# Grouped-query layers of a four-layer cross-attention kernel: other slots for the key, value and output pieces, another order of GpSimd's work

**Profile.** One profiled execution on the slowest core, in us unless ns is written; L12 is line 12 of the kernel. 1 busy time (PEld: TensorE's weight loads), 2 busy tenths in 40 slices (PEclk: granted clock), 3 DMA queues, 4 the chain that ended last, 5 costly groups with the idle time before them and its releaser, 6 DMA issues. The chain is left out here.

```text
span 3437.8 us, 51997 instructions
## 1 busy us (share of the span) xinstructions
PE 3062.2 (89%) x18252; PEld 2783.8 (81%) x18252; DVE 1861.1 (54%) x4413; ACT 1671.6 (49%) x4130; POOL 964.2 (28%) x737
## 2 busy tenths in 40 slices
PE   4579998999678887889999999989999999999699
PEld 4478887888567775779899998988898999999597
DVE  5368787887545555544454545554545444454531
ACT  2367777777524443344444444433444444444250
POOL 0123333232111110223344343431343344344200
PEclk7689999999889998999999999999999999999799
DMA  7633232221232332754444434337434444343111
GB/s 270 175 93 93 76 92 75 76 79 53 61 87 66 81 89 69 210 142 104 104 104 103 116 89 116 96 98 193 121 93 114 95 104 112 91 104 75 37 46 55
DMA packets 283495, 348.69 MB, mean 101 GB/s; under 512 B 170700, under 2 KB 200568, under 8 KB 283264
## 3 DMA queue, kind: packets, MB, share of 16 engines
q1 hardware_dynamic: 283264, 345.68, 38.3%
HBM read 253.55 MB, written 68.08 MB: 94 GB/s over the span
## 5 line engine op out<-in xcount | busy, mean ns | idle before, releaser
L2569 DVE TENSOR_TENSOR wide_pc_l<-wide_C,wide_pc_h 128x448 fp32r<-128x448 f32 x256 | 159.6, 624 | 367.7 <-ACT wide_pc_h L2215 367.4
L861 DVE CUSTOM_DVE_ANT_0 gqa_probs<-gqa_S,gqa_mask 112x375 f32<-112x375 f32 x512 | 276.8, 541 | 140.5 <-PE gqa_S L702 137.0
L2355 PE MATMUL wide_A<-wide_ctx_h,wide_wk_l 128*128 128x376 f32 x1024 | 348.0, 340 | 4.6 <-DVE wide_wk_l L2530 4.6
L2355 PE MATMUL wide_A<-wide_ctx_l,wide_wk_h 128*128 128x376 f32 x1024 | 344.8, 337 | 0.0
L2355 PE MATMUL wide_A<-wide_ctx_h,wide_wk_h 128*128 128x376 f32 x1024 | 344.1, 336 | 0.0
L2543 DVE SCALAR_TENSOR_TENSOR wide_k_l<-wide_A,wide_vecs,wide_k_h 128x375 fp32r<-128x375 f32 x256 | 155.5, 607 | 333.1 <-ACT wide_k_h L2184 332.9
L579 ACT ACTIVATE gqa_probs<-gqa_probs,gqa_neg_max 112x375 f32<-112x375 f32 x512 | 309.4, 604 | 17.0 <-DVE gqa_neg_max L861 16.9
L710 PEld LDWEIGHTS gqa_T<-ident,gqa_probs 112*125 112x125 f32 x1536 | 236.0, 195 | 98.5 <-ACT gqa_probs L579 63.1
L710 PE MATMUL gqa_T<-ident,gqa_probs 112*125 112x112 f32 x1536 | 268.3, 285 | 52.3 <-ACT gqa_probs L579 34.4
L2341 PE MATMUL wide_C<-wide_pt_h,wide_nat_l 125*128 125x448 f32 x768 | 286.8, 373 | 29.7 <-DVE wide_pc_l L2569 27.0
L568 ACT ACTIVATE gqa_pt_h<-gqa_T 125x336 fp32r<-125x336 f32 x512 | 230.0, 449 | 151.6 <-PE gqa_T L710 149.2
(11 more groups left out here) (331 smaller groups left out, 8398.5 us busy)
## 6 DMA issues: line engine op xcount, KB each, us to landing
wide_ctx_raw<-ctx_transposed SPq DMA_DIRECT2D x64, 752.0 KB, 5.0
wide_nat_raw<-in_ctx SPq DMA_DIRECT2D x64, 750.0 KB
wide_q<-wide_queries SPq DMA_DIRECT2D x64, 448.0 KB, 13.9
wide_queries<-wide_pt_h SPq DMA_DIRECT2D x64, 224.0 KB, 2.9
wide_queries<-wide_pt_l SPq DMA_DIRECT2D x64, 224.0 KB, 3.6
wide_o<-wide_appended SPq DMA_DIRECT2D x64, 224.0 KB, 6.8
gqa_ctx_raw<-ctx_transposed SPq DMA_DIRECT2D x16, 752.0 KB, 4.4
L_k_s<-L_k_h SPq DMA_DIRECT2D x64, 188.0 KB, 4.3
```

Source lines behind the costliest of these rows:

```text
L861: vec.tensor_tensor_reduce(probs[:, H % PROBS, :], Sb[H % 2][0:L, 0:S], mask[:, n % 2, :], -1.0, FLT_MAX, ALU.add, ALU.min, neg_max[:, h:h ...
L2355: last = pe.matmul(A[t % 2][:, 0:KEYS], l[:, c, cols], r[:, c, :], start=c == 0 and k == 0, stop=c == DC - 1 and k == 2)
L2569: vec.tensor_tensor(w_pc_l[:, c, :, cols], C[c % 2][:, 0:4 * L].rearrange("p (j l) -> p j l", j=4), w_pc_h[:, c, :, cols], ALU.subtract).t ...
```

**Timings so far.**

| what | us |
|---|---|
| time before, median of 3 (3440.35 to 3448.9) | 3444.75 |
| the profiled execution's own time | 3439.98 |
| its span, at a mean granted TensorE clock of 0.948 | 3437.8 |
| scores of the grouped layers: first and last start | 151.9 and 904.0 |
| TensorE idle there before the turn of probabilities L710, for ScalarE's exponents L579 | 34.4, 11 times, longest 14.0 |
| TensorE idle before L710, for VectorE's low parts L868 | 15.9, 45 times |
| ScalarE idle before L622, for the load of Wo | 33.5, 3 times, longest 13.5 |
| VectorE: one maximum L861, one low part L868 | 0.541 and 0.501 |

**Task.**

```python
def _gqa_forward(hidden_state, encoder_hidden_state, encoder_attention_mask, Wq, bq, Wk, bk, Wv, bv, Wo, bo, gamma, beta):
    q = hidden_state @ Wq + bq
    k = encoder_hidden_state @ Wk + bk
    v = encoder_hidden_state @ Wv + bv
    q = q.reshape(b, l, KVH, GROUPS, HD).transpose(0, 2, 3, 1, 4)
    k = k.reshape(b, s, KVH, HD).transpose(0, 2, 1, 3)
    v = v.reshape(b, s, KVH, HD).transpose(0, 2, 1, 3)
    scores = jnp.einsum('bkgld,bksd->bkgls', q, k) * scale
    scores = scores + encoder_attention_mask[:, :, None, :, :]
    attn = jax.nn.softmax(scores, axis=-1)
    out = jnp.einsum('bkgls,bksd->bkgld', attn, v)
    out = out.transpose(0, 3, 1, 2, 4).reshape(b, l, H)
    out = out @ Wo + bo
    x = out + hidden_state
    mu = jnp.mean(x, axis=-1, keepdims=True)
    var = jnp.var(x, axis=-1, keepdims=True)
    return (x - mu) * jax.lax.rsqrt(var + EPS) * gamma + beta
```

**Patch.** TensorE: the key pieces go from slots 9 to 14 to slots 5 to 10; the nine value pieces, one per slot from 20 to 28, go to slots 20, 20, 21, 23, 24, 24, 26, 28, 28; the twelve output pieces are spread to slot 25, and the first half's pieces signal of their own when they are read (`half_read`); queries that began in slot 1 begin in slot 0, and odd ones use bank R. ScalarE and VectorE take the keys in slots 11 and 12 instead of 15 and 16. VectorE takes the output in slots 27 to 29, and its `norm` moves from slot 27 to slot 3 of the step after. GpSimd: the first context part of a step and the seven value heads are split at the end of the step before the last; `new_row` no longer stands between them and `repeat(n, 1)`; `power` and `new_row` now follow the three other context parts and the last value head.

```diff
--- before.py
+++ after.py
@@ -312,29 +312,29 @@
         mask_landed = [sem(f"mask_landed{u}") for u in range(2)]
         ctx_landed, ctx_hi, ctx_lo = (sem(n) for n in ("ctx_landed", "ctx_hi", "ctx_lo"))
         (s_ready, max_ready, exp_done, pt_ready, pt_hi, pt_lo, o_ready, recip_made, inverse, turned_inv, spread_made, scaled, o_hi, o_lo,
-         out_ready, y_made, stat_made, moment_made, var_ready, rstd_ready, normed, with_gamma, row_made) = (
+         half_read, out_ready, y_made, stat_made, moment_made, var_ready, rstd_ready, normed, with_gamma, row_made) = (
              sem(n) for n in (
                  "s_ready", "max_ready", "exp_done", "pt_ready", "pt_hi", "pt_lo", "o_ready", "recip_made", "inverse", "turned_inv",
-                 "spread_made", "scaled", "o_hi", "o_lo", "out_ready", "y_made", "stat_made", "moment_made", "var_ready",
+                 "spread_made", "scaled", "o_hi", "o_lo", "half_read", "out_ready", "y_made", "stat_made", "moment_made", "var_ready",
                  "rstd_ready", "normed", "with_gamma", "row_made"))
 
 
 
-        turn_at = {(0, 1): 4, (0, 4): 5, (0, 17): 6, (0, 20): 7, (3, 17): 8, (3, 20): 9, (4, 17): 10, (5, 17): 11,
+        turn_at = {(0, 0): 4, (0, 14): 5, (0, 17): 6, (0, 20): 7, (3, 17): 8, (3, 20): 9, (4, 17): 10, (5, 17): 11,
                    (7, 17): 12, (7, 20): 13, (8, 17): 14, (9, 17): 15}
-        query_at = {(0, 23): 4, (1, 1): 5, (1, 23): 6, (2, 1): 7, (5, 23): 8, (6, 1): 9, (6, 23): 10, (7, 1): 11,
-                    (9, 23): 12, (10, 1): 13, (10, 23): 14, (11, 1): 15}
+        query_at = {(0, 23): 4, (1, 0): 5, (1, 23): 6, (2, 0): 7, (5, 23): 8, (6, 0): 9, (6, 23): 10, (7, 0): 11,
+                    (9, 23): 12, (10, 0): 13, (10, 23): 14, (11, 0): 15}
         piece_at = {(0, 7 + c): (1, c) for c in range(4)} | {(0, 28 + c): (2, c) for c in range(4)}
-        piece_at |= {(3, 8 + 2 * c): (3, c) for c in range(4)} | {(8, 22 + c): (4, c) for c in range(4)}
-        piece_at |= {(9, 1 + c): (5, c) for c in range(4)}
-        key_slots, value_slots = range(9, 15), range(20, 29)
-        output_slots = (7, 8, 8, 10, 12, 12, 14, 16, 16, 17, 18, 19)
+        piece_at |= {(3, 8 + 2 * c): (3, c) for c in range(4)} | {(8, 27 + c): (4, c) for c in range(4)}
+        piece_at |= {(9, 4 + c): (5, c) for c in range(4)}
+        key_slots, value_slots = range(5, 11), (20, 20, 21, 23, 24, 24, 26, 28, 28)
+        output_slots = (8, 11, 12, 12, 13, 14, 15, 16, 16, 19, 22, 25)
 
         def turn_bank(k):
             return (T[0], T[1], O, E)[k] if k < 4 else A
 
         def query_bank(u):
-            return (Sb[0], Sb[1], R, E)[u] if u < 4 else A
+            return (Sb[0], Sb[1], R, E)[u] if u < 4 else A if u % 2 == 0 else R
 
         def window(t, kv):
             start = VW * t + P * kv - 32 * (kv % 4)
@@ -446,20 +446,20 @@
             load_norm(0)
             for n in range(STEPS0):
                 more = n + 1 < STEPS0
-                if n == 9:
-                    load_norm(1)
                 if more:
                     load_mask(n + 1)
                 if n + 2 < STEPS0:
                     load_context(n + 2)
-                if (n, 1) in query_at:
-                    store_queries(query_at[n, 1])
+                if (n, 0) in query_at:
+                    store_queries(query_at[n, 0])
                 if n == 4:
                     load_wo(1, 0)
                 if more:
                     store_keys(n + 1)
                     load_stacks(n + 1, 0)
                     load_stacks(n + 1, 1)
+                if n == 9:
+                    load_norm(1)
                 if n == 0:
                     load_wo(0, 1)
                     load_kv(1)
@@ -532,31 +532,32 @@
             for k in range(4):
                 add_bo(k)
             split_values(0, 0)
+            split_context(1, 0)
             for n in range(STEPS0):
-                more = n + 1 < STEPS0
                 if n >= 1:
                     repeat(n - 1, 1)
                 if n == 0:
                     add_bo(4)
-                    add_bo(5)
-                for c in range(DC):
-                    if c == 2:
-                        split_values(n, 1)
-                    if more:
+                if n + 1 < STEPS0:
+                    for c in range(1, DC):
                         split_context(n + 1, c)
-                repeat(n, 0)
-                for s in (17, 20):
+                split_values(n, 1)
+                if n >= 2:
+                    power(n - 2)
+                    new_row(n - 2)
+                for s in (14, 17, 20):
+                    if s == 17:
+                        repeat(n, 0)
                     if (n, s) in turn_at:
                         add_bo(turn_at[n, s])
-                if n >= 1:
-                    power(n - 1)
-                if more:
+                if n + 2 < STEPS0:
+                    split_context(n + 2, 0)
+                if n + 1 < STEPS0:
                     split_values(n + 1, 0)
-                if n >= 1:
-                    new_row(n - 1)
             repeat(STEPS0 - 1, 1)
-            power(STEPS0 - 1)
-            new_row(STEPS0 - 1)
+            for n in (STEPS0 - 2, STEPS0 - 1):
+                power(n)
+                new_row(n)
 
         @block.scalar
         def _(act):
@@ -629,8 +630,8 @@
 
             def output(n, half):
                 act.wait_ge(scaled, 2 * n + half + 1)
-                if n >= 1 and half == 0:
-                    act.wait_ge(out_ready, n)
+                if n >= 1:
+                    act.wait_ge(out_ready if half else half_read, n)
                 act.activation(o_h[:, half, :], o[:], ACT.Copy).then_inc(o_hi, 1)
 
             for c in range(DC):
@@ -664,7 +665,7 @@
                         spread_out(n - 1, 1)
                     if s == 5 and n >= 1:
                         output(n - 1, 1)
-                    if s == 15 and more:
+                    if s == 11 and more:
                         key(n + 1)
                     if s == 19:
                         spread_out(n, 0)
@@ -766,7 +767,7 @@
                 g = u % 4
                 if part == 0:
                     if u >= 4:
-                        take("A", q_lo, u + 1)
+                        take("R" if u % 2 else "A", q_lo, u + 1)
                     pe.wait_ge(st_lo, 4 * (3 * (u // 8) + 1))
                     pe.wait_ge(h_lo, 4 * (u // 4 + 1))
                 l, r = ((wq_l, h_h), (wq_h, h_l), (wq_h, h_h))[part // 2]
@@ -794,8 +795,8 @@
                 for g in range(part % 2 * 2, part % 2 * 2 + 2):
                     last = pe.matmul(R[0:L, :], l[:, half, g * L:(g + 1) * L], r[:, half, g, :],
                                      start=unit == 0 and g == 0, stop=unit == 11 and g == 3)
-                if unit == 11:
-                    last.then_inc(out_ready, 1)
+                if unit == 5 or unit == 11:
+                    last.then_inc(half_read if unit == 5 else out_ready, 1)
 
             def fill(n, s):
 
@@ -804,15 +805,17 @@
                     spread_inv(n - 1, 1)
                 if s == 18:
                     spread_inv(n, 0)
-                for first in (1, 23):
+                for first in (0, 23):
                     if (n, first) in query_at and first <= s < first + 6:
                         queries(query_at[n, first], s - first)
                 if (n, s) in turn_at:
                     turn_rows(turn_at[n, s])
                 if more and s in key_slots:
                     keys(n + 1, s - key_slots[0])
-                if more and s in value_slots:
-                    values(n + 1, s - value_slots[0])
+                if more:
+                    for part in range(9):
+                        if value_slots[part] == s:
+                            values(n + 1, part)
                 if n >= 1:
                     for unit in range(12):
                         if output_slots[unit] == s:
@@ -961,9 +964,9 @@
                     split_kv(1, 0)
                 if n == B - 1 and s == 0:
                     split_kv(1, 1)
+                if s == 12 and more:
+                    key(n + 1)
                 if s == 16:
-                    if more:
-                        key(n + 1)
                     invert(n, 0)
                 if s == 20:
                     scale(n, 0)
@@ -978,15 +981,15 @@
                         scale(n - 1, 1)
                     elif s == 6:
                         low_output(n - 1, 1)
-                    elif s == 21:
+                    elif s == 27:
                         take_output(n - 1)
-                    elif s == 23:
+                    elif s == 28:
                         statistics(n - 1)
-                    elif s == 25:
+                    elif s == 29:
                         moments(n - 1)
                         variance(n - 1)
-                    elif s == 27:
-                        norm(n - 1)
+                if n >= 2 and s == 3:
+                    norm(n - 2)
 
```

(1 more changed line is left out.)

**Outcome.** The edit cost 0.89% of the run time.

The changed kernel takes 3476.31 us (median of 4 runs, 3473.33 to 3477.18) against 3445.93 us before (median of 4): 30.4 us more, a ratio of 1.0089 with a 95% interval of 1.0077 to 1.0101. It is slower. The profiled execution took 3476.24 us, its span is 3474.1 us, and the mean granted TensorE clock is 0.943, against 0.948 before. In it the scores of the grouped layers start from 150.8 to 935.8 us, against 151.9 to 904.0 us before. The stage is 32.9 us longer, so the loss lies in the stage that the change touches.

What follows compares the result with a forecast made beforehand. TensorE was taken to set the pace of the 16 steps, losing by waiting. Sum: 3444.75 + 25 (13 steps) - 4 (steps 1 and 15) - 8 (spread pieces) = 3458 us, range 3425 to 3482.

Steps and rivals of the forecast that it cites:

- TensorE would lose through VectorE: Steps' slot 3: `norm` waits for GpSimd's `power`, 8.4 us after release; head 5 turns near 459.1 against 457.23, about 1.9 us lost.
- the old wait for the repeat: Slot 2, 14 steps: TensorE's 30.1 us wait for GpSimd's repeat of the inverse sums; about 30 us go.
- The size of the stand: VectorE stands from about 453.5 to 457.4; 13 steps lose 25 us in all, the old 30 us counted already as won.
- Step 15 without the chain: Steps 1 and 15 have no chain of GpSimd work before `power` and win 2 us each.
- better spread pieces: TensorE's new piece slots: can win perhaps half of the 15.9 us waited for low parts, 8 us in the sum.
- these waits, for the load of Wo, stay: TensorE behind ScalarE, 34.4 us, mostly where that waits for Wo: the Wo waits stay, as load and use both move.
- The forecast's +13 us: Whole kernel: the net of + 25 - 4 - 8 on 3444.75, giving 3458 us.
- The rival of the forecast: VectorE's stand mostly slack, or GpSimd ahead of slot 3: only the repeat's 30 and 8 us count, 3407 us; faster 0.2.

**Why the forecast of a slower kernel held, and where its sum was short.**

**The main cause.** The change is slower because it put VectorE's `norm` into slot 3 of a step while GpSimd makes the value that it needs, `power`, only after three context parts and a value head. VectorE stood there 61.5 us in 14 steps, TensorE stood behind it, and its granted clock fell to 1.2 GHz in or just after the stands. With that one 0.56 us instruction moved ahead of the contexts and all else left changed, the kernel took 3414.0 instead of 3476.3 us: the late `power` costs 62.3 us, and the rest of the change wins. The four kernels beside the kernel before (3447.1 us), in us:

| | `power` early | `power` late |
|---|---|---|
| new order of GpSimd, old slots | 3417.7 | 3489.0 |
| new order of GpSimd, new slots | 3414.0 | 3476.3 (the change) |

So the new order with `power` early took 29.4 us off, the new slots another 3.6 us, and the late `power` adds 62.3 us.

**That TensorE would lose through VectorE: right.** The forecast counted 8.4 us from TensorE's release of GpSimd to the end of `power`, from the rows of the kernel before alone; the trace after has 8.45 us. It put VectorE's stand at about 4 us per step; it was 4.4 us.

**That the old wait for the repeat would go and was worth 30 us: right.** Its row of 30.1 us is gone, and the exchange of the repeat with gamma and beta alone, in the kernel before, won 27.0 us. The size came about another way than forecast, though: idle rows of 13.8 us net came up elsewhere, so 16.3 us of idle time went, and 13.6 us less of TensorE's work ran at half clock.

**The size of the stand: short, with no term for the clock.** The forecast had the old wait gone (30 us won), then 25 us lost above it in 13 steps and 4 us won in two, so the stand itself at 51 us. It was 62.3 us with the new slots and 71.3 us with the old ones. The idle time for low parts was sized well: 53.2 us went with the stand. Two terms were not in the sum. Other waits took 13.1 us of that back, so that the idle rows net fell by 40.1 us. And TensorE's work ran slower after the stands: it was busy at half clock for 83.5 us of the stage with `power` late and 41.3 us with it early. In one step the same two slots took 5.46 us after a stand and 3.05 us without, 2.41 us lost. At that share the 42.2 us more at half clock are an estimate of 18.6 us; the stage itself, from the first to the last scores, was 56.6 us shorter with `power` early, which leaves 16.5 us beside the idle rows. With the old slots the same estimate is 22.6 us, and 21.8 us are left. Against the kernel before, which had 43.2 us at half clock itself, it gives 17.8 us where 12.1 us are left, so it is rough. In the Trainium skill, "TensorE: Matmul & The Clock Gate", section "Terms", the penalty is about the throttled time times (1 - K/N), which is half of it at half rate; the trace agrees roughly, with 2.41 us lost of 5.46 us of work at 0.50, somewhat under half.

**Step 15 without the chain: wrong, and small.** The forecast had two steps win 2 us each, the second and the last. The last has no context parts, but `power` still comes there after the last value head, before which GpSimd itself waited 1.76 us for TensorE; TensorE stood 2.78 us in it, and 14 steps lost, not 13.

**That better spread pieces win 8 us: near.** With `power` late the new slots are worth 12.7 us, with `power` early 3.6 us, inside the noise. The reason given was wrong, though, and the size is luck. It was to be half of the 15.9 us of waits for low parts; these were 24.1 us with the new slots where `power` came early, and 23.1 us with the old ones. What fell was the wait for exponents, 34.4 to 5.8 us. The forecast had said that these waits, for the load of Wo, stay. ScalarE's own idle time before Wo went from 13.5, 9.3 and 10.7 us to 0, 2.9 and 1.8 us. The first of the three was not won but covered: TensorE now stands for its first keys while that load lands (next paragraph). For the third, the pieces that use Wo came three slots later in their step. How much each moved slot is worth was not measured.

**What was not foreseen: the first keys wait 20.0 us.** Moved from slot 9 to 5, the first step's key pieces come before their contexts; with the old slots and the new order that wait was 3.8 us. GpSimd begins to split them when the load lands, and the last part is done just before TensorE goes on (both lines from the changed kernel):

```profile
173.29 0.50 POOL L484 CAST gqa_ctx_h<-gqa_ctx_raw 128x376 fp32r<-128x376 f32 x1 [30.27 <-DMA gqa_ctx_raw<-ctx_transposed]
...
179.57 0.97 POOL L486 TENSOR_TENSOR gqa_ctx_l<-gqa_ctx_raw,gqa_ctx_h 128x376 fp32r<-128x376 f32 x1
```

```profile
180.65 0.96 PE L736 MATMUL gqa_A<-gqa_ctx_h,gqa_wk_l 128*128 128x376 f32 x2 [20.04 <-issue]
```

In this stand ScalarE's first wait for Wo disappears: in the kernel before TensorE stood 14.0 us behind it. So about half of the 28.6 us less for exponents lies in the same time as the 18.1 us more before the keys. The balance of the two rows, 10.5 us less, stands where the forecast had 8 us less for low parts.

The forecast's +13 us was idle time alone. Measured in the stage are 20.8 us of idle time and 12.1 us beside it, for which the clock is the only cause that the rows show. The idle time is 8 us over the forecast because low parts took 16 us more than it had without the stand (24.1 instead of some 8), the stand 2 us more, and keys and exponents together 10.5 us less. So two misses partly cancelled by luck, and the clock came on top. The rival of the forecast, that the stand is slack and the time 3407 us, fell; its price for a kernel without the stand was close to the 3414.0 us measured.

**What to carry to other kernels.**

When a value crosses from a slow engine to one that the bottleneck waits for, count the slow engine's whole list from its last release to the instruction that makes the value, and compare it with the slot at which the other engine asks. The shortest instruction of the list goes first when somebody stands for it: here 0.56 us of GpSimd, put ahead of 5.5 us of work that was needed later, won 62 us, though the key pieces then waited 8.4 us more for that work. A stand of TensorE costs more than its length once the clock has fallen (2.41 us more in the step read above), so price a new stand with the slowed work behind it.

**What the runs showed of the hardware that was not expected.**

In the changed kernel 13 stands of TensorE of 2.92 to 5.48 us before the turn of head 5 each ended in a first group of turns of 0.94 us instead of 0.48 to 0.55 us, so at half clock. After the stand of 2.78 us, and after one wait of 1.20 us for low parts, the first group ran at full clock (0.55 us), and the granted clock fell 0.8 and 0.6 us later. Whether a shorter wait does it cannot be told from its length. The kernel before has nine waits of 2.39 to 2.42 us for the repeat: with six of them the clock fell, before their end or up to 1.3 us after it, and with three it did not. Three of them, and the 6 us after each (columns as above):

```profile
739.47:745.47 6.00, 5.38 (x33) 4.42 (x34) 4.75 (x12) 5.06 (x15) 5.76 (x13) 1.00 0.01 1
407.53:413.53 6.00, 5.65 (x28) 5.04 (x29) 3.81 (x11) 4.20 (x13) 5.68 (x14) 0.72 0.00 0
317.83:323.83 6.00, 6.00 (x32) 5.60 (x33) 4.59 (x12) 5.03 (x15) 5.76 (x13) 0.72 0.01 3
```

```profile
317.83 0.57 PE L783 MATMUL gqa_E<-ident,gqa_spread 112*128 112x112 f32 x4 [2.39 <-POOL gqa_spread L511]
...
319.43 0.81 PE L710 MATMUL gqa_T<-ident,gqa_probs 112*125 112x112 f32 x3
```

The wait at 317.83 us ended at full clock, and the second turn after it ran at half. From the end of the wait to the start of the third turn it is 3.35 us at 407.53 (to 410.88) and 1.99 us at 739.47 (to 741.93, less a wait of 0.47 us). A wait of that length costs its own time, or its own time and, by these two, some 1.4 us more. The five waits of 1.56 to 1.80 us for the repeat in the same kernel were followed by no fall.
